# A new written order of all pieces on all engines in a cross-attention and FFN block

**Profile.** How to read it: one execution, slowest core, us unless ns; L and a number is a source line. 1 busy time by engine, 2 the same in 40 slices (tenths; PEclk the granted TensorE clock), 3 DMA queues, 4 the chain that set the end, 5 groups by cost and what they waited for, 6 DMA issues and landing times.

```text
span 616.1 us, 14167 instructions
## 1 busy us (share of the span) xinstructions
PE 563.3 (91%) x5056; PEld 348.4 (57%) x5056; DVE 485.9 (79%) x1505; ACT 363.7 (59%) x668; POOL 255.8 (42%) x339
## 2 busy tenths in 40 slices
PE   0846888799999999999999999999998999799997
PEld 0633343357754775467745765476645764376683
DVE  2377768999899889988999999988998898744321
ACT  3533675787754765556665576576644764475261
POOL 4043041123552078424464166306711464248274
PEclk9956999699999999999999999999997999799999
DMA  8662465571222033211322412112203000101000
GB/s 299 221 210 85 106 200 113 121 267 37 80 60 73 14 83 111 58 50 40 102 83 70 112 37 81 44 31 66 73 3 95 2 28 29 53 3 53 1 36 34
DMA packets 57158, 50.30 MB, mean 82 GB/s; under 512 B 8000, under 2 KB 46976, under 8 KB 57088
## 3 DMA queue, kind: packets, MB, share of 16 engines
q1 hardware_dynamic: 55600, 48.79, 26.9%
q10 hardware_dynamic: 1488, 0.61, 0.4%
HBM read 35.21 MB, written 9.44 MB: 72 GB/s over the span
## 4 chain that ended last, share of the span: by engine, by line
PE 73%; DVE 13%; issue 8%; POOL 2%; ACT 2%; DMA 1%; POOLq 0%; SPq 0%; DVEq 0%
PE work L982 25%; PE work L993 12%; PE av L890 8%; PE work L921 7%; PE work L960 5%; DVE junk L741 5%; PE sc L862 5%; PE sc L880 4%; DVE ws L750 2%; PE work L931 2%; DMA cin<-in_ctx_t 1%; PE work L907 1%; PE work L941 1%; PE sc L876 1%; PE work L969 1%
## 5 line engine op out<-in xcount | busy, mean ns | idle before, releaser
L741 DVE CUSTOM_DVE_ANT_0 junk<-sc,mq 128x256 bf16<-128x256 f32 x496 | 180.0, 418 | 26.5 <-PE sc L862 26.0
L750 DVE SCALAR_TENSOR_TENSOR ws<-sc,padc,mask_k 128x1024 f32<-128x1024 f32 x112 | 143.3, 1279 | 19.4 <-PE sc L880 18.0
L614 ACT ACTIVATE ws<-ws 128x1024 f32<-128x1024 f32 x112 | 116.8, 1053 | 19.7 <-DVE ws L750 19.4
L538 POOL TENSOR_TENSOR ff<-ga,up 128x256 f32<-128x256 f32 x96 | 69.3, 729 | 120.7 <-DVE ga L826 117.0
L982 PE MATMUL work<-h_h,wg 128*128 128x256 f16 x384 | 90.4, 276 | 0.0
L982 PE MATMUL work<-h_l,wg 128*128 128x256 f16 x384 | 89.8, 274 | 0.0
L982 PE MATMUL work<-h_h,wu 128*128 128x256 f16 x384 | 89.4, 273 | 0.0
L982 PE MATMUL work<-h_l,wu 128*128 128x256 f16 x384 | 89.3, 273 | 0.0
L674 ACT ACTIVATE up<-work,fuse_s 128x256 f32<-128x256 f32 x96 | 45.2, 471 | 55.5 <-PE work L982 55.5
L993 PE MATMUL work<-wd,f_h 128*128 128x512 fp8e4 x192 | 73.0, 380 | 0.1
L993 PE MATMUL work<-wd,f_l 128*128 128x512 fp8e4 x192 | 72.8, 379 | 0.0
(11 more groups left out here) (116 smaller groups left out, 1013.6 us busy)
## 6 DMA issues: line engine op xcount, KB each, us to landing
qs<-q_scratch SPq DMA_DIRECT2D x96, 64.0 KB, 2.4
xin<-in_x SPq DMA_DIRECT2D x8, 512.0 KB, 4.6
cin<-in_ctx_t SPq DMA_DIRECT2D x8, 512.0 KB, 4.5
xb<-in_x SPq DMA_DIRECT2D x8, 512.0 KB, 4.7
att_u<-un SPq DMA_DIRECT2D x128, 32.0 KB, 2.0
out_x<-yt SPq DMA_DIRECT2D x16, 256.0 KB, 2.2
ks<-k_scratch SPq DMA_DIRECT2D x48, 64.0 KB, 2.4
q_scratch<-qh SPq DMA_DIRECT2D x16, 128.0 KB, 2.5
```

The lines of the kernel that those rows point to most:

```text
L538: pool.tensor_tensor(ff[:, n % RING, :], ga[:, n % RING, :], up[:, n % RING, :], ALU.mult).then_inc(ff_done, 1)
L614: act.activation(ws[:, unit, :, :], ws[:, unit, :, :], ACT.Exp, scale=1.0 / SSC).then_inc(exp_done, 1)
L741: last = dve.tensor_tensor_reduce((junk, junk_1)[maxima_banks(n, b)][:, j, :], sc[maxima_banks(n, b)][:, place(j)], mq[b % 2][:, t, :], 1. ...
L750: dve.scalar_tensor_tensor(out=ws[:, n % 4, :, :], in0=sc[1][:, :].rearrange("p (j l) -> p j l", j=HPG), scalar=padc[b % 2][:, kt:kt + 1], ...
```

**Old kernel.**

- median of 3 runs: 612.08 us (609.9 to 614.79)
- profiled execution, span: 616.1 us
- PE busy: 563.3 us, 91%
- DVE busy: 485.9 us, 79%
- ACT busy: 363.7 us, 59%
- POOL busy: 255.8 us, 42%
- DMA: 50.30 MB, mean 82 GB/s

**Reference program.**

```
x = x + tanh(g_xattn[0]) * attention(layernorm(x), ctx)   # q,k,v,o projections, masks, softmax
x = x + tanh(g_ffn[0]) * ffn(layernorm(x))
ffn(h) = (silu((h @ gate8) * gate_scale) * ((h @ up8) * up_scale)) @ down8 * down_scale
```

**Change tried.** All five lists are replaced by others with the same words in the same numbers (560 on PE, 523 on ACT, 489 on DVE, 296 on POOL, 138 on SP). They come from a planner that also counted the changes between TensorE's array shapes. No instruction is added, removed or altered; the choice of PSUM banks and the numbers waited for follow from the lists. The diff, cut: in PE's list its first lines, the first lines that were added and, as removed and as added, the lines around batches 5 and 6; of the other lists the first lines.

```
 PE_ORDER = order("""
-    k xT*2 q*2 v xT*2 maxima*3 q maxima*6 mrow q maxima k maxima scores maxima scores xT maxima scores weighted
-    maxima scores v maxima scores weighted maxima scores xT maxima mrow scores maxima weighted scores maxima q
-    maxima scores q scores maxima weighted scores maxima scores maxima weighted scores maxima weighted mrow scores
-    maxima scores maxima weighted scores maxima k scores maxima weighted scores maxima v scores maxima scores maxima
-    weighted spread*2 scores xT weighted xT maxima scores out scores maxima mrow out scores q maxima weighted scores
-    maxima weighted scores x2T*2 maxima q maxima scores weighted gu scores maxima gu*2 scores maxima gu k maxima
...
-    scores down_b maxima scores mrow out*2 weighted scores weighted maxima scores maxima x2T*2 scores v maxima
-    weighted gu scores maxima gu*2 scores maxima weighted gu maxima scores gu maxima gu scores maxima mrow gu*2
...
-    scores weighted spread down_b spread scores maxima weighted down_b maxima scores out mrow scores out weighted*2
-    scores*2 x2T*2 scores weighted scores gu scores gu scores gu weighted scores gu scores weighted gu weighted gu*5
-    spread gu spread gu down_a out*2 down_b down_a x2T*2 down_b gu*12 down_a*2 down_b*2
+    xT*2 k q*2 v maxima*2 xT*2 maxima*2 q maxima*3 k maxima*2 mrow maxima q maxima scores maxima scores xT*2
+    maxima scores weighted maxima scores maxima scores weighted maxima scores v mrow scores maxima weighted
+    scores maxima q scores maxima scores maxima weighted scores maxima q maxima scores weighted maxima scores
+    maxima weighted scores maxima mrow scores maxima weighted scores maxima k maxima scores weighted maxima
+    scores*2 v weighted scores maxima spread scores spread xT*2 weighted scores maxima out maxima out mrow
+    maxima scores q scores maxima weighted scores x2T q x2T scores maxima weighted scores maxima gu weighted
+    maxima scores gu maxima gu maxima scores gu maxima gu scores maxima mrow gu weighted maxima scores gu maxima
+    gu scores maxima gu weighted scores maxima k scores weighted maxima gu scores maxima gu scores weighted
+    maxima scores gu down_a mrow scores v weighted scores maxima spread down_a spread maxima down_b scores
+    maxima out*2 weighted scores maxima xT down_b xT maxima scores weighted x2T*2 q maxima scores q maxima
...
+    maxima scores gu weighted scores maxima gu*2 down_a scores spread maxima weighted scores down_a spread
+    scores maxima mrow down_b maxima scores out weighted maxima scores out weighted maxima scores down_b scores
+    weighted maxima scores x2T*2 v scores weighted scores gu maxima gu maxima gu scores maxima gu mrow maxima gu
+    maxima scores gu maxima weighted scores gu maxima scores gu weighted scores maxima gu scores gu weighted
+    scores maxima gu*2 down_a spread maxima scores weighted down_a spread scores maxima weighted down_b mrow out
+    scores out weighted scores down_b scores*2 x2T*2 weighted scores gu scores gu scores gu weighted scores gu
+    scores weighted gu weighted gu*5 spread gu spread gu out down_a out down_b down_a x2T*2 down_b gu*12
+    down_a*2 down_b*2
...
 ACT_ORDER = order("""
-    setup cT*2 setup*2 norm1 k xT*2 q setup*2 slab*2 gates setup q norm1 xT*2 cT q cT slab mrow norm1 q k exp*3 slab
-    exp sums exp sums xT exp xT mrow exp cT exp cT slab q sums exp slab exp q sums exp*2 sums exp sums mrow exp*3
...
+    setup norm1 setup cT xT cT setup*3 xT k q*2 norm1 xT*2 slab*2 cT*2 slab gates k setup mrow slab q norm1 q
+    exp*4 xT sums exp sums exp xT mrow exp*2 slab sums exp q exp sums exp slab*2 exp q cT sums exp cT sums exp
...
 DVE_ORDER = order("""
-    setup stats1 setup shift1 setup*2 k xT*2 q setup v stats1 setup*2 q gates shift1 setup xT*2 maxima*8 q stats1
-    maxima shift1 maxima k maxima q maxima*4 v maxima xT maxima xT maxima*4 q maxima*3 stats1 maxima*2 shift1 q
...
+    stats1 shift1 setup*4 xT*2 k setup q stats1 setup*2 shift1 q v maxima*2 xT*2 maxima*7 stats1 maxima shift1
+    setup maxima q k maxima*4 q maxima xT*2 maxima stats1 maxima gates maxima*3 q maxima*4 q maxima v shift1
+    maxima*2 scores k scores maxima scores recip scores spread scores v maxima spread xT scores maxima xT maxima
...
 POOL_ORDER = order("""
-    cT*2 power_0*2 pad_row cT*2 pad_row mrow padc power_0 padc mrow pad_row cT add_bo mrow power_0 cT split_att*2
...
+    power_0 cT*2 padc power_0 pad_row*2 cT*2 mrow power_0 mrow pad_row cT power_0 cT mrow padc split_att padc
+    split_att add_bo mrow power_1 fuse mrow cT power_0 fuse*3 fsplit fuse cT fsplit pad_row fuse fsplit add_bo
...
 SP_ORDER = order("""
-    load_c slab*2 load_x put_k put_q get_k get_q slab load_x put_q slab get_q slab put_q rows get_q put_k load_c
-    get_k put_q rows slab load_xb slab load_x get_q put_q gather rows slab get_q den gather put_k slab get_k put_q
...
+    put_k load_x get_k put_q slab get_q slab put_q load_c slab get_q slab load_x load_c rows slab*2 put_q put_k
+    get_q get_k load_x put_q rows slab*2 get_q slab gather rows load_xb slab den slab put_q gather get_q put_k
+    get_k load_c load_x put_q slab rows get_q put_q gather rows get_q load_xb den load_c put_k get_k gather rows
```

More of the change, by code:

```diff
@@ L89 @@
[L89 to L98, removed]
@@ new lines @@
+    scores maxima gu weighted maxima scores gu*2 maxima scores gu weighted scores maxima gu*2 v weighted scores
+    maxima spread down_a maxima scores spread down_b maxima scores down_a mrow scores maxima down_b xT out xT
+    out scores weighted q scores weighted x2T*2 scores maxima q maxima gu weighted maxima scores gu maxima gu
+    scores maxima gu weighted scores maxima gu scores gu maxima scores mrow gu k maxima gu weighted scores
+    maxima weighted scores gu v maxima scores gu*3 scores maxima weighted down_a maxima spread scores down_a
@@ new lines @@
+    weighted spread scores maxima down_b maxima scores down_b maxima out xT maxima scores mrow xT out maxima
+    weighted q scores weighted maxima scores x2T*2 q k maxima gu scores weighted maxima gu scores gu maxima
+    scores gu maxima weighted scores gu mrow maxima scores gu maxima gu scores maxima gu weighted scores v
+    maxima scores weighted gu maxima scores gu weighted scores maxima gu scores down_a gu weighted maxima spread
+    scores down_a scores maxima down_b spread maxima down_b scores maxima mrow out maxima out k maxima scores xT
@@ L116 @@
[L116 to L125, removed]
@@ L138 @@
[L138 to L141, removed]
-    scores gu maxima scores gu maxima scores gu maxima scores gu maxima gu scores maxima scores k gu scores gu v
@@ new lines @@
+    maxima gu*2 maxima scores maxima gu*2 maxima scores gu maxima scores maxima gu scores maxima gu*2 scores
+    maxima scores maxima gu scores maxima scores k gu scores maxima gu recip scores gu v spread maxima scores
+    maxima spread scores down maxima out shift1 out scores shift2 maxima xT down xT scores maxima x2T*2 maxima
+    scores q scores q maxima scores gu maxima gu stats1 gu scores gu maxima scores*2 maxima gu scores maxima k
+    gu scores maxima gu scores maxima gu*2 scores maxima gu recip gu*2 maxima scores v spread maxima scores
@@ new lines @@
+    spread shift1 scores maxima*2 down xT down scores out xT out scores shift2 scores q maxima x2T*2 scores
+    maxima q maxima scores maxima gu scores gu maxima scores gu maxima scores gu maxima gu scores gu stats1
+    maxima scores gu k scores maxima gu v gu maxima scores recip gu*2 scores gu maxima*2 spread scores maxima
+    scores spread maxima scores down shift1 maxima down out maxima scores xT*2 out maxima shift2 scores q stats1
+    x2T*2 maxima scores maxima q scores k gu maxima scores gu maxima gu scores maxima scores gu maxima scores
@@ new lines @@
+    maxima gu scores gu maxima scores gu*2 maxima scores v maxima scores gu scores maxima scores gu*2 recip gu
+    scores maxima spread maxima scores maxima spread down scores maxima down out maxima shift1 out maxima shift2
+    scores xT k scores xT maxima scores x2T*2 maxima scores maxima q maxima scores gu*2 scores maxima q scores
+    gu maxima*2 scores gu*2 scores maxima gu scores gu maxima gu maxima scores gu maxima scores gu recip gu*2
+    scores spread scores maxima spread maxima scores down scores maxima out scores maxima out scores shift2
@@ L171 @@
+    fsplit*3 power_1 add_y*2 fuse*3 fsplit fuse fsplit*3 fuse*3 fsplit fuse fsplit*2 fuse*3 fsplit fuse fsplit*4
+    add_y*2
 """)
 SP_ORDER = order("""
-    load_c slab*2 load_x put_k put_q get_k get_q slab load_x put_q slab get_q slab put_q rows get_q put_k load_c
-    get_k put_q rows slab load_xb slab load_x get_q put_q gather rows slab get_q den gather put_k slab get_k put_q
-    slab*2 rows load_c slab load_x load_xb put_q get_q rows get_q put_q load_c den put_k gather*2 get_k get_q load_x
@@ new lines @@
+    get_q get_k load_x put_q rows slab*2 get_q slab gather rows load_xb slab den slab put_q gather get_q put_k
```

(6 more changed lines are left out.)

87 lines of the change are left out of this document (37 added, 50 removed).

**Effect.** The edit saved 1.3% of the run time.

The new order takes 604.03 us (median of 4 runs, 602.24 to 607.34) against 612.54 beside it (4 runs, 609.9 to 614.79): a ratio of 0.9868, with a 95% interval of 0.9829 to 0.9908 (the two medians alone give 0.9861). Run again later, unchanged, it took 607.41 us (8 runs) against 612.5 (25 runs): 0.9923 (0.9894 to 0.9952). The two intervals just overlap; the median of all twelve is 606.8 us. So it is faster, by 0.8 to 1.3%. The profiled execution has a span of 605.5 us against 616.1, at a mean granted clock of 0.973 against 0.961.

What follows compares the result with a forecast made beforehand. Start and two dents bound by waits, the middle by matmuls on a full PE. 616.1 - 6 (start) + 1.7 (work to pay back) + 0.1 (shape changes) - 6.5 (dents) = 605.4, x 0.9935 = 601.5 us; range 593.5 to 614.5.

Steps and rivals of the forecast that it cites:

- rival 1: Start is taken back by late copies and the exps' pace: 607.4 us; chance 0.28 together with rival (3).
- the start: 0 to 141 us, up to batch 0's first gu: earlier copies and masks, net -4.3 us.
- the two dents: Low-clock stretches at 450 and 525 us, behind out of batches 5 and 6: together -6.5 us, ends 0 and -12.
- the middle: gu of batch 0 to out of batch 5: same lengths, no new wait above 1 us; 0, ends -1 and +5.
- The changes between shapes: TensorE's array-shape changes, 369 old and 370 new, 0.10 us each: +0.1 us in sum.
- I take 6 of the 8: Of the 8 us by which DVE's first maximum comes earlier, 6 survive until the first gu; ends 0 and 8.
- rival 2: Slower: get_q 1 of batch 1 behind slabs 6 and 7, and similar places, come late: 621.8 us; chance 0.11.
- a sign that the prediction had named as one of being wrong: PE or DVE waiting at 60 to 100 us for copies.
- Scaling the profiled time: Forecast span 605.4 us times 0.9935, the old median 612.08 over its profiled span, giving 601.5 us.
- Dent 5: Behind out of batch 5, 6.0 us lost; down_b 1 covers the chain to x2T, about 1 left: gain 5.
- Dent 6: Behind out of batch 6, 6.8 us lost; DVE's adds stay on the path, about 5 remain: gain 1.5.
- The new order keeps down_b 1 back: Behind out of batch 5: down_b's 2.70 us makes 6.1 us of PE work, covering the chain to x2T.

Runs made afterwards that it cites:

- c1: New kernel with, at 9 places of TensorE's order, the second of a maxima and scores pair moved behind the following gu: 613.74 us, 1.0016.
- d1: Old kernel with down_b 1 of batches 4 and 5 alone moved from ahead of out to behind it, on PE and DVE: 613.2 us, 1.0004.
- g1: New kernel with get_q 1 of batch 1 ahead of slabs 6 and 7 on SP's queue: 603.33 us, 0.9848.
- g2: New kernel with, on SP's queue, get_q 1 of batch 1 ahead of slab 6 and rows 1 ahead of put_q 1 of batch 2: 603.89 us, 0.9872.
- d2: New kernel with down_b 1 of batches 4 and 5 put back ahead of out: 614.96 us, 1.0062.
- d3: Old kernel with the second down_b of batches 4 and 5 behind scores 9 of batches 6 and 7, on TensorE and DVE: 613.45 us, 1.0014.
- i2: Old kernel, pieces between out and gu of batches 5 and 6 arranged as in the new, second down_b of batches 4 and 5 moved later: 613.06 us, 1.0012.
- l1: Old kernel's order up to gu 11 of batch 3, the new order from there on, all engines: 631.15 us, 1.0309.
- i1: Old kernel, pieces between out and first gu of batches 5 and 6 arranged as in the new, second down_b kept ahead of out: 615.03 us, 1.0051.

**Why the prediction was right, and where it was not.**

- **The total.** 601.5 us was forecast and 604.03 measured, inside the 595 to 606 that the forecast called likeliest; the median of all twelve runs, 606.8, lies just above that and next to the 607.4 of rival 1, though still inside the whole range. In the profiled execution 605.4 was forecast and 605.5 measured, and that this fits so well is luck, since two errors cancel in it: net of the work moved, the start won 2.2 us for 4.3 forecast, the two dents 9.0 for 6.5, and the middle, where 0 was forecast, lost 0.5.
- **The changes between shapes** move nothing: right. It was one more change, and c1 confirms the price of 0.10 us. What the pairing of maxima and scores does is worth more than its changes (c1: 6 us against 0.9).
- **The start: the step that failed**, "I take 6 of the 8". The first maximum came as foretold (32.35 for 32.5), with the q reads (26.32) as what PE waited for last. Of the lead of 8 us, gu 0 had 3.7 (137.75 for 134 to 137). And the profile of before was itself a late one: its gu 0 is 2.8 to 4.2 us behind that of five other traces with the same start, against d1 mostly by q of batch 0 at half speed. Against their mean, 137.9, the new start (mean 137.1) wins 0.8 us, and has 1.5 us less work done by then. So what the runs show is rival 1's first half, the start is taken back. The medians say the same, as an estimate: behind gu 0 6.9 us were won, and the medians differ by 8.5 us in the first four runs and by 5.7 over all twelve, so the start was worth between 1.6 and -1.2 us. The mechanism of rival 2 is there in small: get_q 1 of batch 1 late behind slabs 6 and 7 (PE waits 1.63 us at 90.42, a sign that the prediction had named as one of being wrong), then rows 1 (g1, g2). With both taken away g2's trace has gu 0 5.5 us earlier.
- **Scaling the profiled time** by 0.9935 was wrong in kind. The late start was a number of microseconds of one execution and not a share of any: 604.03 is 0.9976 of 605.5. In every run on record the time is 1.8 us more than the span (607.34 for 605.5), so that the profiled execution of before took some 617.9 us, an estimate, 5.4 above the median of 612.5.
- **The middle**, 0: from gu 0 to gu 4 the lead goes from 3.7 to 2.9 us, 0.5 of it in lost time and the rest in work; DVE at 24.3 of 25 us did not become what PE waits for. Right.
- **Dent 5**: gain 5 forecast, 4.4 measured (6.0 to 1.6), no wait above 1 us, clock 1.00. Right. One sum in it is off: what the old order had behind out of batch 5 was called 3.3 us, its terms add up to 3.4, and the pieces (weighted, scores, weighted, maxima, scores, maxima) to 3.1. Nothing else hangs on it.
- **Dent 6: mis-sized.** 1.5 forecast; 3.5 in section 6 (5.7 to 2.2) and 1.1 in section 7 behind it (1.2 to 0.1), so 4.6. I read scores 7.8 as waiting for DVE; in the new order DVE takes it ahead of the norm's shift, so that only scores 7.10 waited (1.38).
- **The reason given for the dents is incomplete.** What it said, "The new order keeps down_b 1 back", is necessary (d2: without it 8.8 us are lost) and not sufficient (d1, d3, i2: in the old order at most 1.7 of 7 us). A filler that is moved uncovers DVE's lag at the place that it leaves. What differs besides is that the new order spreads its long pieces all along the section. That this is the rest of the gain was read from the traces (down_b 4.0 beside DVE's 4 us), and wasn't tested by a kernel of its own; l1 shows that the last 240 us of the order hold what is needed behind out, but which of the moved pieces carry it stays open.

**What to carry to other kernels.**

Where two engines are both nearly full, a wait can't be removed by moving one long piece into it: look first at what that piece covers where it stands now. Spreading such pieces over the whole section is what the better order does here; that it is the cause wasn't tested. Judge an order from cut to cut of the trace (here: from the first gu on, 474.7 to 467.8 us, repeated to 0.1 us in a second trace), and take several traces of the start before a few microseconds of it are believed. Orders of several queues are one plan; half of one and half of another is no half of the gain (three joined orders were 1.6 to 3.7% slower than the old one).

**What the runs showed of the hardware.**

- In i2 two waits of 1.67 and 0.71 us, in 4 us with PE busy 1.62, were followed by a granted clock of 0.50, the 1.2 GHz level: matmuls of out began 0.43 us apart (452.30, 452.73) rather than 0.22, and the piece took 4.38 us rather than 2.69. So the clock added 1.7 us behind 2.4 us of waits. In the new kernel one wait of 1.38 us (523.40) was followed by no fall: the clock of its stretch is 1.00.
- Executions of one written order differ by up to 4 us ahead of gu 0 (137.2 to 141.4 with the old start), the largest part seen being q of batch 0 at half speed (8.15 us for 5.24). Behind it they repeat: from gu 0 to gu 4 the old order takes 268.1 us in all five traces that have it (before, d1, d3, i1, i2).
